# Float32 logits on two halves of the array, and a four-round search with two conditional rounds

**Trace summary.** How to read it: one execution, slowest core, us unless ns; L and a number is a source line. 1 busy time by engine, 2 the same in 40 slices (tenths; PEclk the granted TensorE clock), 3 DMA queues, 4 the chain that set the end, 5 groups by cost and what they waited for, 6 DMA issues and landing times.

```text
span 2026.5 us, 27384 instructions
## 1 busy us (share of the span) xinstructions
PE 1671.4 (82%) x8488; PEld 1267.2 (63%) x8604; DVE 1827.4 (90%) x4364; ACT 1407.4 (69%) x1615; POOL 1280.7 (63%) x2394
## 2 busy tenths in 40 slices
PE   4649999859999999999854968946799499999995
PEld 3327777647777777778623746735577377777775
DVE  5689999999999999998348999999999999999988
ACT  3467888748878888885557747835688388888851
POOL 0366666526656666663258866878688888888852
PEclk8869999979999999999976988978899799999998
DMA  4024555525545555556101212202222022222243
GB/s 178 1 84 167 175 175 174 174 84 174 173 153 171 173 172 172 169 197 219 71 1 41 88 48 89 89 20 70 88 87 88 6 89 89 89 89 89 89 156 99
DMA packets 67232, 231.06 MB, mean 114 GB/s; under 512 B 6672, under 2 KB 28368, under 8 KB 62160
## 3 DMA queue, kind: packets, MB, share of 16 engines
q1 hardware_dynamic: 61824, 161.50, 24.6%
q10 hardware_dynamic: 5200, 67.29, 9.1%
HBM read 216.45 MB, written 12.32 MB: 113 GB/s over the span
## 4 chain that ended last, share of the span: by engine, by line
DVE 52%; POOL 18%; PE 15%; issue 9%; ACT 4%; DMA 1%; DVEq 1%; ACTq 0%; POOLq 0%
DVE small L1084 10%; DVE below L1079 8%; DVE bufs L1214 7%; DVE bufs L1042 7%; PE ps_adj L469 3%; POOL g L854 3%; DVE small L1098 3%; DVE window L1096 3%; PE ps_logits L422 3%; PE ps_turn L445 2%; PE ps_att L456 2%; POOL top_of L900 2%; POOL g L856 2%; PE ps_logits L408 2%; DVE below L1166 1%
## 5 line engine op out<-in xcount | busy, mean ns | idle before, releaser
L655 ACT ACTIVATE probs_t<-ps_turn 128x512 f32<-128x512 f32 x512 | 288.1, 597 | 344.3 <-PE ps_turn L445 329.3
L445 PE MATMUL ps_turn<-eye_sb,bufs 128*128 128x128 f32 x2048 | 317.5, 296 | 210.3 <-DVE bufs L1214 162.6
L456 PE MATMUL ps_att<-probs_t,xa 128*128 128x256 f32 x1920 | 424.1, 379 | 1.4 <-ACT probs_t L655 1.4
L445 PEld LDWEIGHTS ps_turn<-eye_sb,bufs 128*128 128x128 f32 x2048 | 230.5, 147 | 300.6 <-DVE bufs L1214 177.9
L456 PEld LDWEIGHTS ps_att<-probs_t,xa 128*128 128x128 f32 x1920 | 364.6, 190 | 56.5 <-ACT probs_t L655 1.9
L422 PE MATMUL ps_logits<-qk 128*128 128x512 bf16 x1420 | 344.3, 385 | 58.2 <-DVE bufs L1042 50.7
L1084 DVE MAX8 small<-below 128x8 f32<-128x256 f32 x1056 | 351.5, 411 | 2.2
L1079 DVE SCALAR_TENSOR_TENSOR below<-bufs,top_of 128x4096 f32<-128x4096 f32 x66 | 296.4, 4490 | 31.9 <-POOLq L901 26.9
L1042 DVE TENSOR_SCALAR_CACHE_REDUCE bufs<-ps_logits 128x1024 f32<-128x1024 f32 x256 | 302.4, 1212 | 11.6 <-PE ps_logits L422 10.7
L1214 DVE SCALAR_TENSOR_TENSOR bufs<-bufs,tests 128x4096 f32<-128x4096 f32 x64 | 286.8, 4481 | 6.0 <-DVE bad_any L1070 6.0
L422 PEld LDWEIGHTS ps_logits<-qk 128*128 128x128 bf16 x1536 | 150.5, 99 | 224.1 <-DVE bufs L1042 60.2
(11 more groups left out here) (236 smaller groups left out, 2308.0 us busy)
## 6 DMA issues: line engine op xcount, KB each, us to landing
adj_buf<-adj_t SPq DMA_DIRECT2D x256, 512.0 KB, 4.4
xf<-adj ACTq DMA_DIRECT2D x32, 2048.0 KB, 8.0
z_sum<-z_pair SPq DMA_DIRECT2D x30, 128.0 KB, 1.8
xa<-x SPq DMA_DIRECT2D x8, 256.0 KB, 5.3
bufs<-x SPq DMA_DIRECT2D x1, 2048.0 KB, 18.7
x_shifted<-bufs SPq DMA_DIRECT2D x1, 2048.0 KB, 6.3
xa_next<-fin SPq DMA_DIRECT2D x16, 128.0 KB, 2.2
xf_next<-fin SPq DMA_DIRECT2D x16, 128.0 KB, 2.1
```

The costliest lines, as they stand in the source:

```text
L445: mm = pe.transpose(ps_turn[:, f % 2, j * P:(j + 1) * P], bufs[:, buf, blk * P:(blk + 1) * P], eye_sb[:])
L456: mm = pe.matmul(ps_att[:, 0:2 * P], xa[:, j, :], probs_t[:, j, :], start=(j == 0), stop=(j == NT - 1))
L655: act.activation(probs_t[:, 4 * f:4 * f + 4, par * P:(par + 1) * P], ps_turn[:, f % 2, :].rearrange("p (j i) -> p j i", i=P), ACT.Copy).th ...
```

**Old kernel.**

| | before |
|---|---|
| time, median of 3 runs (lowest to highest) | 2028.4 us (2027.81 to 2033.79) |
| time of the profiled execution | 2028.34 us |
| its span | 2026.5 us |
| VectorE (DVE) busy | 1827.4 us (90%) |
| TensorE matmul (PE) busy | 1671.4 us (82%) |
| ScalarE (ACT) busy | 1407.4 us (69%) |
| GpSimd (POOL) busy | 1280.7 us (63%) |

**Reference program.**

```python
def _top_p_attention(X, W1, W2, W3):
    q = X @ W1.T @ W2.T
    k = X @ W3.T
    logits = q @ k.T / TAU
    probs = jax.nn.softmax(logits, axis=-1)
    idx = jnp.argsort(-probs, axis=-1)
    sp = jnp.take_along_axis(probs, idx, axis=-1)
    cs = jnp.cumsum(sp, axis=-1)
    keep_sorted = cs - sp < TOP_P
    ...                                  # mask from keep_sorted
    A = probs * mask
    return A / jnp.maximum(A.sum(-1, keepdims=True), 1e-12)

R = S + jnp.eye(N); R = R / R.sum(-1, keepdims=True)
for n in range(2):
    A = _top_p_attention(Xa, W1, W2, W3)
    Xf = R @ Xf
    Xa = A @ Xa
    Z = Z + Xf @ U1[n].T + Xa @ U2[n].T
out = x + layernorm(X + Z) * ln_g + ln_b  # X: the normed x; W1: 64x128, W2: 64x64, W3: 64x128
```

**Modification.** q and k are kept in float32. The keys of even groups of 512 lie on partitions 0 to 63, those of odd groups on 64 to 127; q is there on both halves. Each 512 columns of logits are one float32 product over 64 partitions. The splitting into bfloat16 parts (ACT, DVE and POOL work in both builds of q and k) is gone. The Gram matrix of the features and the moments for the guess read the upper 16 bits of the float32 values.

The search takes four rounds. If any row of the tile is open after them, two more rounds follow and the test is made again on 48 values; only then is the search repeated with a moved bound. Up to eight equal values at a cut are dropped by one replacing pass instead of the scan; the vote on that is part of the vote after the added rounds.

```diff
-ROUNDS = 5
+ROUNDS = 4
+WIDE = 6
...
-        qk = sb("qk", [P, 5, N], BF16)
-        q_ab, q_ac, k_ab, k_ba, k_ca = (qk[:, i, :] for i in range(5))
+        q_sb = sb("q_sb", [P, N])
+        k_sb = sb("k_sb", [P, N // 2])
+        q_top, xa_top = (ap.bitcast(BF16)[:, 1::2] for ap in (q_sb[:], xa[:].rearrange("p t d -> p (t d)")))
...
+        halves = (slice(0, DA), slice(DA, 2 * DA))
+        def keys_of(g):
+            return k_sb[halves[g % 2], bass.ts(g // 2, BANK)], key_parts[halves[g % 2], g // 2:g // 2 + 1]
...
-                        rows = xa[:, G * g + j, :]
+                        rows = xa_top[:, bass.ts(G * g + j, D)]
...
                     for b in range(2):
-                        dst = ps_logits[:, c % 2, b * BANK:(b + 1) * BANK]
-                        cols = slice((2 * c + b) * BANK, (2 * c + b + 1) * BANK)
-                        for m, (q, k) in enumerate(((q_ab, k_ab), (q_ab, k_ba), (q_ac, k_ca))):
-                            mm = pe.matmul(dst, q[:, bass.ts(t, P)], k[:, cols], start=(m == 0), stop=(m == 2))
+                        mm = pe.matmul(ps_logits[:, c % 2, b * BANK:(b + 1) * BANK], q_sb[halves[b], bass.ts(t, P)],
+                                       k_sb[halves[b], bass.ts(c, BANK)], start=True, stop=True)
...
-                    for w in range(2):
-                        act.activation(first[w][:, cols], ps_logits[:, i, w * BANK:(w + 1) * BANK], ACT.Copy,
-                                       accum_out=key_parts[:, g:g + 1] if w else None).then_inc(part1_ready, 1)
+                    act.activation(q_sb[:, cols], ps_logits[:, i, 0:BANK], ACT.Copy).then_inc(q_copied, 1)
                     if n + 1 < end:
                         take_x(n + 1)
-                    act.wait_ge(part1_sub, 2 * n + 1)
-                    act.activation(q_ab[hi, cols], rest[i][0][hi, :], ACT.Copy).then_inc(part2_ready, 1)
-                    act.wait_ge(part1_sub, 2 * n + 2)
-                    act.activation(k_ab[hi, cols], rest[i][1][hi, :], ACT.Copy).then_inc(part2_ready, 1)
-                    act.activation(k_ba[lo, cols], rest[i][1][lo, :], ACT.Copy).then_inc(part2_ready, 1)
+                    if step == 0:
+                        keys, part = keys_of(g)
+                        act.activation(keys, ps_logits[halves[g % 2], i, BANK:2 * BANK], ACT.Copy, accum_out=part)\
+                            .then_inc(k_copied, 1)
...
-            def place_parts(step):
...
-                    for w in range(2):
-                        dve.wait_ge(part1_ready, 2 * n + w + 1)
-                        if w == 1:
-                            dve.tensor_copy(k_ab[lo, cols], k_ca[lo, cols])
-                        dve.tensor_tensor(rest[i][w], ps_logits[:, i, w * BANK:(w + 1) * BANK], first[w][:, cols],
-                                          ALU.subtract).then_inc(part1_sub, 1)
+                    if step == 1:
+                        keys, part = keys_of(g)
+                        dve.wait_ge(qk_ready, n + 1)
+                        dve.tensor_scalar(keys, ps_logits[halves[g % 2], n % 2, BANK:2 * BANK], 1.0, None, ALU.mult, ALU.add,
+                                          accum_out=part).then_inc(k_copied, 1)
...
-                for r in range(ROUNDS):
-                    best = window[:, 8 * r:8 * r + 8]
-                    link(dve.max(best, small[:]))
-                    if r < ROUNDS - 1:
-                        link(dve.match_replace(small[:], best, small[:], -1.0))
...
+                search_rounds(0, rounds)
+                test(8 * rounds)
+            def search_rounds(start, end):
+                for r in range(start, end):
+                    if r > 0:
+                        link(dve.match_replace(small[:], window[:, 8 * r - 8:8 * r], small[:], -1.0))
+                    link(dve.max(window[:, 8 * r:8 * r + 8], small[:]))
...
-            def drop_ties(e):
-                link(dve.reciprocal(up, cut))
-                link(dve.tensor_scalar(gate, lack, over, up, sub, mul))
-                link(dve.tensor_scalar(gate, gate, 0.5, 1.0, ALU.max, add))
-                link(dve.tensor_scalar(below[:], e, cut, None, ALU.is_equal))
-                link(dve.tensor_tensor_scan(below[:], below[:], below[:], 0.0, add, ALU.max))
-                link(dve.scalar_tensor_tensor(out=below[:], in0=below[:], scalar=gate, in1=e, op0=is_ge, op1=mul))
-                link(dve.scalar_tensor_tensor(out=e, in0=below[:], scalar=cut, in1=e, op0=ALU.not_equal, op1=mul))
...
+            def drop_few_ties(e):
+                link(dve.tensor_scalar(tied_list[:], eight[:], ratio, cut, is_lt, mul))
+                link(dve.match_replace(below[:], tied_list[:], e, 4.0))
+                link(dve.scalar_tensor_tensor(out=e, in0=below[:], scalar=cut, in1=e, op0=is_gt, op1=mul))
...
                 with dve.If(failed > 0):
                     restart()
-                    window_failed()
-                    not_whole = all_bad()
-                    with dve.If(not_whole > 0):
+                    search_rounds(ROUNDS, WIDE)
+                    test(8 * WIDE)
+                    grade()
+                    worst = all_bad()
+                    with dve.If(worst >= MISSED):
                         restart()
                         move_top(par)
-                        window_cut(e, par)
+                        window_cut(e, par, WIDE)
...
-                    link(dve.tensor_scalar(bad[:, 0:1], b2, 1.0, None, mul))
-                    tied = all_bad()
-                    with dve.If(tied > 0):
+                    tied = dve.value_load(bad_any[0:1, 5:6].bitcast(I32))
+                    with dve.If(tied >= TIED):
                         restart()
-                        drop_ties(e)
+                        drop_few_ties(e)
```

More of the change, by code:

```diff
@@ L31 @@
 ROOT = 1.0 / 64
+CUT_ONCE = 1.0028
 AHEAD = 13.0
@@ L109, in program @@
         key_gram = sb("key_gram", [DA, DA], BF16)
-        key_parts = sb("key_parts", [P, NB + 1])
+        key_parts = sb("key_parts", [P, NB // 2 + 1])
         key_sum = sb("key_sum", [P, 2], BF16)
@@ L115, in program @@
         flags = sb("flags", [P, 4])
+        eight = sb("eight", [P, 8])
+        share = sb("share", [P, 4])
+        tied_list = sb("tied_list", [P, 8])
         below = sb("below", [P, N])
@@ L127, in program @@
         x_shifted = bufs[:, 3, :].rearrange("p (t d) -> p t d", d=D)
-        x_out = qk[:, 1:3, :].rearrange("p a n -> p (a n)").bitcast(F32).rearrange("p (t d) -> p t d", d=D)
+        x_out = q_sb[:].rearrange("p (t d) -> p t d", d=D)
         adj_rows = xf[:].rearrange("p t d -> p (t d)")
         squares = bufs[:, 1, :].rearrange("p (t d) -> p t d", d=D)
-        gain = q_ab[:, 0:2 * D].bitcast(F32)
+        gain = k_sb[:, 0:D]
         shift = z_pair[:, 0, :]
         small = sb("small", [P, 8 * PIECES])
-        window = sb("window", [P, 8 * ROUNDS])
-        window_sum = sb("window_sum", [P, 1 + 8 * ROUNDS])
-        window_tmp = sb("window_tmp", [P, 8 * ROUNDS])
+        window = sb("window", [P, 8 * WIDE])
+        window_sum = sb("window_sum", [P, 1 + 8 * WIDE])
+        window_tmp = sb("window_tmp", [P, 8 * WIDE])
         bad = sb("bad", [P, 32])
@@ L155, in program @@
         x_t = [build_tile(2 * i) for i in range(2)]
-        rest = [[build_tile(4 + 4 * i + 2 * w) for w in range(2)] for i in range(2)]
         G = BANK // P
-        lo, hi = slice(0, DA), slice(DA, 2 * DA)
-        first = (q_ac, k_ca)
+        halves = (slice(0, DA), slice(DA, 2 * DA))
+        def keys_of(g):
+            return k_sb[halves[g % 2], bass.ts(g // 2, BANK)], key_parts[halves[g % 2], g // 2:g // 2 + 1]
         loaded_x = [sem(f"loaded_x{g}") for g in range(NB)]
@@ L174, in program @@
         qk_ready = sem("qk_ready")
[L175 to L179, removed]
+        q_copied = sem("q_copied")
+        k_copied = sem("k_copied")
         logits_ready = sem("logits_ready")
@@ L340, in _ @@
             pe.wait_ge(loaded_w, 16 * 5)
+            pe.wait_ge(consts, 4)
             for half in range(2):
@@ L380, in moments_of @@
                     n = NB * step + g
-                    pe.wait_ge(placed, n + 1)
+                    pe.wait_ge(q_copied, n + 1)
                     if g >= 2:
                         pe.wait_ge(spread_used, n - 1)
-                    pe.matmul((ps_att, ps_adj)[g % 2][0:DA, :], key_gram[:], q_ab[0:DA, g * BANK:(g + 1) * BANK],
+                    pe.matmul((ps_att, ps_adj)[g % 2][0:DA, :], key_gram[:], q_top[0:DA, g * BANK:(g + 1) * BANK],
                               start=True, stop=True).then_inc(spread_ready, 1)
@@ L387, in moments_of @@
                 for t in range(NT):
-                    pe.matmul(ps_turn[:, 0, 2 * t:2 * t + 2], q_ab[:, bass.ts(t, P)], key_sum[:], start=True, stop=True)
+                    pe.matmul(ps_turn[:, 0, 2 * t:2 * t + 2], q_top[:, bass.ts(t, P)], key_sum[:], start=True, stop=True)
                 pe.wait_ge(spread_used, NB * (step + 1))
@@ L405, in product @@
```

(91 more changed lines are left out.)

**Outcome.** The edit saved 4.6% of the run time.

The changed kernel takes 1936.7 us (median of 4 runs, 1935.1 to 1939.46) against 2028.4 us: a ratio of 0.9544, with a 95% interval of 0.9523 to 0.9565. The profiled execution took 1935.1 us, its span is 1933.3 us. In the experiments a ratio is to the kernel before as it ran beside that run (medians 2032.1 us for the first four and 2027.3 us for the last two); the savings given for the first two are what their ratios make of 2028.4 us.

A forecast was written before the change was run, and what follows sets the result against it. VectorE was taken to bound the tile loops, a loop through TensorE, ScalarE and VectorE the builds. 45 + 26 - 40 + 30 + 8 = 69 us less, about 1955 us, range 1915 to 1995.

The forecast's parts named there:

- the prediction's sum of 69 us: Whole kernel: 45 (search round), 26 (tie scan) and 38 (30 and 8, builds) saved, 40 lost to added branches.
- Builds: Two builds of q and k: no splitting and bfloat16 Gram products save some 30 us in the first, 8 in the second.
- Ties: Branch of three tiles with the 8.7 us scan: a replacing pass supersedes it, 26 us less.
- The round: Search in each of 64 tiles: one round of eight fewer saves about 0.7 us each, 45 us.
- Added branches: Tile loops: window of 32 instead of 40 opens rows in six more tiles at 7 us, 40 us back; called weakest term.
- TensorE, expected to overlap the two halves: Logits: a tile's eight float32 products cost about 8 us in sequence, half that overlapped, against 5.4 us; VectorE stays the limit.
- The 1990 us given for no overlap: Tile loops: halves of the array that do not overlap would only hold the gain to about 1990 us.

The follow-up runs named there:

- the first four: Against the changed kernel: old search 1984.9 us; old products 1996.6 us; one chunk's products on one half 1942.5 us; branch without last resort 1921.9 us.
- the last two: Against the changed kernel: Gram matrix from float32 products again, 1971.0 us; four products in a row on the same half, 2113.5 us.
- the first two: New q, k and float32 logits with the search of the kernel before, 1984.9 us; new search with the old products, 1996.6 us.

**Why the prediction was right, and where it was wrong.**

The change saved 92 us (2028.4 to 1936.7). 1955 us was predicted, with a range of 1915 to 1995; the prediction's sum of 69 us gives 1959, so the 1955 it named is 4 us off its own terms. Each of the 64 tiles ends with a pass of VectorE that masks the tile's rows. By the starts of these passes the 93.2 us between the two profiled spans are: 44.1 us in the two builds of q and k, 28.0 us in three tiles with ties, 19.9 us in 55 plain tiles (which take no branch in either kernel) from the search round that is left out, 18.8 us from one tile that no longer repeats its search, less 17.6 us that branches cost more (two tiles that take it newly, 13.6 us, and one that moves its bound in both, 4.0 us). The largest cause is the builds: with the new products alone and the old search the kernel took 1984.9 us, 2.3% or 46 us less than the kernel before beside it, and its plain tiles were as long as before.

- Builds, 38 us predicted (30 and 8). Right in size: 36.7 and 7.4 us. The reason was half right: it named the splitting and the float32 Gram products. With the splitting gone but the Gram products in float32 again, the first tile came only 3.6 us later and the second build no later, so 33.1 of the 36.7 us and the whole of the second build's gain go with the splitting. What the prediction did not see is TensorE's clock. Before, TensorE stood idle for 5.33 us in front of four of the eight groups of the first build, and its granted clock was 0.66 to 0.69 of full speed around their products; after, it stood idle for at most 1.2 us in front of the groups from the third on, and the granted clock was 1.00. The float32 Gram products of such a group took 1.71 us in the chain before and 0.89 us without the splitting. What smaller Gram products bring while the splitting stays was not run.
- Ties, 26 us predicted for the scan replaced by one pass: 28.0 us. This is near in part by luck. The prediction took off the scan and put the pass that replaces it at nothing. Four passes over the row, 20.0 us (a comparison 2.36, the scan 8.69, two more of 4.5), became two of 8.9 us together (the replacing pass 4.41); of these 11.1 us a tile 9.3 arrived; such a tile also pays for the added rounds.
- The round, 45 us predicted (0.7 us for each of 64 tiles). The price was right: a plain tile is 0.76 us shorter at the median. The step that missed is that it would arrive every time: 41.8 us were due in the 55 plain tiles, 19.9 came. VectorE's idle time behind the vote on open rows grew from 12.4 to 35.3 us (in the plain tiles from 9.7 to 26.6), where it jumps over a branch whose code has become longer. With the never-reached last resort taken out of that code the idle time was 14.5 us and the kernel took 1921.9 us, 14.8 us less. The prediction had no term for code that is not executed. In the changed kernel a transfer of instructions began 1.7 to 2.2 us before the end of each of the eleven longest waits there for which the profile shows no releaser; such waits came to 14.6 us in all, against 1.1 us in the kernel before and 0.2 us with the last resort taken out. The Trainium skill, "Runtime: NRT & Kernel Launch", section "Instruction fetch mechanics", says that prefetch is sequential and that a taken branch to a target outside the loaded pages has to wait for a fetch; the trace agrees, by these transfers and by waits of up to 2.2 us behind them.
- Added branches, the term called weakest: six at 7 us, 40 us back. The price was right (6.8 us each), the number was wrong: two tiles took the branch newly, 13.6 us. And the prediction did not see that 48 values instead of 40 can spare a repeated search: tile 10 is 18.8 us shorter. It is so with the new search on the old products as well (17.6 us) and not with the new products and the old search, so the new search did it. In all, 40 us lost were forecast and 1.2 us gained (18.8 minus 13.6 minus 4.0).
- TensorE, expected to overlap the two halves so that VectorE stays the limit. The overlap is shown. With four consecutive products on one half they took 3.70 us instead of 1.99, and the kernel 2113.5 us (32.8 us of it in one tile that repeated its search). A tile's eight products were busy for 4.2 us in the changed kernel and 7.6 us on one half, where the prediction had half of 8 and 8. The 1990 us given for no overlap was far too mild. The Trainium skill, "TensorEngine Tiling (Array Packing)", section "Tiling Modes", says that different tiles of the array can load weights and multiply in parallel; the trace agrees, by 1.99 against 3.70 us.
- The sum took its terms as independent. Whether they are stays open: with the old bfloat16 products the new search alone saved 35 us, the products alone 46, both together 92. So some 11 us come only with both, with a doubt of about 6 us (an estimate from the intervals of the three ratios), and 7.6 us of them are one tile that took the branch only in the run with the search alone. VectorE waited 19.2 us for logits in that run and 8.2 us with both, but in the plain tiles it waited less for the guess (4.7 against 11.4 us).

The total thus fell within the range while two steps missed in opposite directions: the round brought 25 us less than forecast, the branches cost 41 us less. That they partly cancelled is luck.

What stays open: the shorter branch brings the plain tiles 32.4 of the 41.8 us, and what is missing went into a longer wait for GpSimd's guess (in these tiles 18.1 us against 11.4 in the changed kernel and 5.7 before). Why the guess comes too late there no run takes apart. Nor does one tell whether the idle time behind the vote goes with the length of the skipped code or with where the code behind it lies.

**What to carry to other kernels.**

Cut the span at one instruction that every tile has, and compare stretch by stretch: a total of 92 us came apart into a handful of terms, two of them single tiles of the 64, that no sum of busy time shows. A rarely taken branch costs those who skip it, too: its code is jumped over, and 14.8 us went with code that never ran, so it belongs in the sum. Two parts of a change that are measured alone need not add up (here 35 and 46 against 92 us); before that is put down to engines that wait for each other, look for a tile that took another branch, which was 7.6 us of it here.

**What the runs showed of the hardware.**

Two float32 products over 64 partitions each, on the two halves of the array, cost about what one costs alone: four take 1.99 us when they lie two and two, 3.70 us when all are on one half. In the records the two of a pair start within 0.02 us of each other in the first case, and the steps on one half follow each other at 0.43 us in the second. They need not alternate: with both products of one chunk on one half and both of the next on the other, four still took 1.99 us, as long as all four were free to go; where they came two at a time they took 3.13 us instead of 2.27.

TensorE's granted clock was higher where the other engines kept it waiting less. In the first build it was idle for 5.33 us in front of four of the eight groups before and for at most 1.2 us in front of those from the third on after, the granted clock around these products was at most 0.69 before and 1.00 after, and four transposes that were not changed took 0.66 us instead of 1.11.

A search that depends on a guess makes a kernel's time jump by whole tiles: a float32 Gram matrix in place of one of cut values changed the guess so that one tile of 64 repeated its search, and that tile took 30.4 us more, most of the 34 us that the kernel lost.
